# Linear attention: first products between the last features, head parities in turn in banks of their own, first weight split after the last exponential

### What does this kernel compute?

```python
def _phi(x, proj):
    return jax.nn.elu(x @ proj) + 1.0
h = _ln(x, g1, beta1)
q = _phi((h @ wq).reshape(b, s, H, DH), proj)      # H = 16 heads of DH = 64
k = _phi((h @ wk).reshape(b, s, H, DH), proj)
v = (h @ wv).reshape(b, s, H, DH)
def step(carry, qkv_t):                            # along the tokens
    kv, ksum = carry
    q_t, k_t, v_t = qkv_t
    kv = kv + k_t[..., :, None] * v_t[..., None, :]
    ksum = ksum + k_t
    num = jnp.einsum('bhd,bhde->bhe', q_t, kv)
    den = jnp.einsum('bhd,bhd->bh', q_t, ksum) + 1e-06
    return ((kv, ksum), num / den[..., None])
...
x = x + jnp.moveaxis(outs, 0, 1).reshape(b, s, H * DH) @ wo
```

### Which lines change?

`weights` becomes a pair of head parities: the product for the upper and for the lower 64 partitions are issued in turn, each into a bank of its own (`weights_bank`: six different banks for the first six groups, then two). The first pair is issued ahead of the last `features`, and waits for 12 features only. VectorE masks it ahead of the last feature, and its order after that is changed to suit. `projected` waits for each half of its operand and weight. On ScalarE the split of the first weight moves behind the loop that holds the last scores and the last exponential; on VectorE two of the first normalisations come later.

```diff
@@ -334,6 +334,10 @@
         TURN_BANK = [bank[0], bank[1], bank[4], bank[0]]
         assert NT == 4 and KD == 4 and V_ORDER[2 * NT - 2] == (NT - 1, 0)
 
+        def weights_bank(n):
+
+            return (bank[4], bank[5], bank[0], bank[1], bank[2], bank[3])[n] if n < 6 else bank[n % 2]
+
         def value_bank(b):
 
             return VB[b % 2] if b < B - 1 else TB[2]
@@ -659,11 +663,6 @@
                         upper_vectors(b // 2)
                 if 0 <= s - 6 < B * NKT:
                     upper_values((s - 6) // NKT, (s - 6) % NKT)
-                if s == NG_ALL - 2:
-                    act.wait_ge(pt_done, 2 * (B - 1))
-                    act.wait_ge(t_done, G * (B - 1))
-                    act.wait_ge(nat_lo_ready, NKT * (B - 1))
-                    split_w(0)
 
             def upper_turned(t):
 
@@ -683,6 +682,9 @@
                 nc.scalar.activation(v1[:, t, 8 * u:8 * (u + 1), 0:DH], V_BANK[n % 2][:, :].rearrange("p (h d) -> p h d", d=DH),
                                      ACT.Copy).then_inc(v_ready, 1)
 
+            act.wait_ge(s_step, NG_ALL)
+            act.wait_ge(nat_lo_ready, NKT * (B - 1))
+            split_w(0)
             upper_turned(0)
             act.wait_ge(nat_lo_ready, NKT * B)
             split_w(1)
@@ -1029,12 +1031,12 @@
                         residual(b // 2)
                         dve.wait_ge(x1_ready, b // 2 + 1)
                         first_stats(b // 2)
-                if s == NG_ALL - 1:
+                if s == NG_ALL:
                     dve.wait_ge(nat_lo_ready, NKT * (B - 1))
                     dve.wait_ge(t_done, G * (B - 1))
                     dve.wait_ge(vec_loaded, 32)
                     first_gained(0)
-                if s == NG_ALL:
+                if s == NG_ALL + 3:
                     first_gained(1)
             dve.wait_ge(s_step, NG_ALL)
             split_w(0)
@@ -1083,16 +1085,12 @@
                     negative(n - 1)
                 if n >= 1:
                     feature(n - 1)
-            negative(H - 1)
-            feature(H - 1)
-            dve.wait_ge(mask_ready, 1)
-            NG = 4 * NT
 
             def masked(n):
                 dve.wait_ge(a_done, n + 1)
                 if n >= 2:
                     dve.wait_ge(o_done, n - 1)
-                nc.vector.tensor_tensor(at[n % 2][:, :, :], bank[n % 3][:, :].rearrange("p (h q) -> p h q", h=4),
+                nc.vector.tensor_tensor(at[n % 2][:, :, :], weights_bank(n)[:, :].rearrange("p (h q) -> p h q", h=4),
                                         mask[:, :].unsqueeze(1).to_broadcast([P, 4, P]), ALU.mult).then_inc(a_ready, 1)
 
             def divided(n):
@@ -1117,19 +1115,38 @@
                 dve.wait_ge(ao_done, t + 1)
                 nc.vector.tensor_tensor(x1n[:, t, :], x1n[:, t, :], bank[3][:, :], ALU.add).then_inc(xa_ready, 1)
 
-            for t in range(NT):
-                for n in range(4 * t, 4 * t + 4):
-                    masked(n)
-                    if n % 4 >= 1:
-                        divided(n - 1)
-                    elif t >= 1:
-                        lower_oT(t - 1)
+            dve.wait_ge(mask_ready, 1)
+            masked(0)
+            masked(1)
+            negative(H - 1)
+            feature(H - 1)
+            divided(0)
+            masked(2)
+            divided(1)
+            masked(3)
+            divided(2)
+            masked(4)
+            divided(3)
+            masked(5)
+            for t in range(1, NT):
+                if t >= 2:
+                    masked(4 * t)
+                    masked(4 * t + 1)
+                    attended(t - 2)
+                lower_oT(t - 1)
+                if t >= 2:
+                    dve.wait_ge(xa_ready, t - 1)
+                    tile_stats(x1n, t - 2)
+                divided(4 * t)
+                divided(4 * t + 1)
+                masked(4 * t + 2)
+                masked(4 * t + 3)
+                divided(4 * t + 2)
                 divided(4 * t + 3)
-                if t >= 1:
-                    attended(t - 1)
-                    dve.wait_ge(xa_ready, t)
-                    tile_stats(x1n, t - 1)
+            attended(NT - 2)
             lower_oT(NT - 1)
+            dve.wait_ge(xa_ready, NT - 1)
+            tile_stats(x1n, NT - 2)
 
             dve.wait_ge(vec_loaded, 80)
             dve.wait_ge(oT_done, 2 * NT)
@@ -1538,6 +1555,32 @@
                 product(bank[2 + n % 2][:, :], [(proj2_hi[:, :], proj2_lo[:, :])], [(z_hi[n % 2][:, :], z_lo[n % 2][:, :])]).then_inc(f_done, 1)
 
             pe.wait_ge(proj_lo_ready, 1)
+            def weights(pair):
+
+                t, g = pair // 2, pair % 2
+                pe.wait_ge(phi_ready, 12 + 4 * g if t == 0 else H)
+                if pair >= 1:
+                    pe.wait_ge(a_ready, 2 * pair - (2 if pair == 2 else 0))
+                for m in range(4):
+                    for s in range(2):
+                        half = slice(DH * s, DH * (s + 1))
+                        k, q = (phi[i][half, 4 * g + m, t * P:(t + 1) * P] for i in (1, 0))
+                        mm = nc.tensor.matmul(weights_bank(2 * pair + s)[:, m * P:(m + 1) * P], k, q, start=True, stop=True)
+                        if m == 3:
+                            mm.then_inc(a_done, 1)
+
+            def weighted(n):
+
+                t, g, s = n // 4, n // 2 % 2, n % 2
+                pe.wait_ge(a_ready, n + 1)
+                if n >= 2:
+                    pe.wait_ge(o_ready, n - 1)
+                for m in range(4):
+                    head = 2 * (4 * g + m) + s
+                    mm = nc.tensor.matmul(bank[6 + n % 2][:, m * (DH + 1):(m + 1) * (DH + 1)], at[n % 2][:, m, :], v1[:, t, head, :],
+                                          start=True, stop=True)
+                mm.then_inc(o_done, 1)
+
             for n in range(H):
                 u = 2 + n // 4
                 if n % 4 == 0:
@@ -1547,32 +1590,11 @@
                 product(bank[n % 2][:, :], columns(u, n % 4), xT).then_inc(z_done, 1)
                 if n >= 1:
                     features(n - 1)
+            weights(0)
             features(H - 1)
             pe.wait_ge(fixed_ready, 2)
-            pe.wait_ge(phi_ready, H)
-
-            def weights(n):
-
-                t, g, s = n // 4, n // 2 % 2, n % 2
-                if n >= 3:
-                    pe.wait_ge(a_ready, n - 2)
-                half = slice(DH * s, DH * (s + 1))
-                for m in range(4):
-                    k, q = (phi[i][half, 4 * g + m, t * P:(t + 1) * P] for i in (1, 0))
-                    mm = nc.tensor.matmul(bank[n % 3][:, m * P:(m + 1) * P], k, q, start=True, stop=True)
-                mm.then_inc(a_done, 1)
-
...
+            weighted(0)
+            weighted(1)
 
             def heads_transposed(t):
                 pe.wait_ge(o_ready, 4 * t + 4)
@@ -1586,32 +1608,41 @@
 
             def projected(t, part):
 
+                pe.wait_ge(oT_lo_ready, 2 * t + 1 + part // 2)
                 if part == 0:
-                    pe.wait_ge(oT_lo_ready, 2 * t + 2)
                     pe.wait_ge(*lower(6))
-                    pe.wait_ge(*lower(7))
                     if t >= 1:
                         pe.wait_ge(xa_ready, t)
+                    if t == 0:
+                        pe.wait_ge(a_ready, 6)
+                if part == 2:
+                    pe.wait_ge(*lower(7))
                 some = slice(2 * part, 2 * part + 2)
                 mm = product(bank[3][:, :], [(oT_hi[:, k, :], oT_lo[:, k, :]) for k in range(HD // P)][some],
                              (rows(6) + rows(7))[some], part == 0, part == 3)
                 if part == 3:
                     mm.then_inc(ao_done, 1)
 
-
-            for t in range(NT):
-                weights(4 * t)
-                if t >= 1:
-                    heads_transposed(t - 1)
-                weights(4 * t + 1)
-                if t == 0:
-                    weights(2)
-                for i in range(4):
-                    weighted(4 * t + i)
-                    if t >= 1:
-                        projected(t - 1, i)
-                    if i < 2 and not t == i == 0:
-                        weights(4 * t + i + 2)
+            weights(1)
+            weights(2)
+            weighted(2)
+            weighted(3)
+            for t in range(1, NT):
+                if t == 1:
+                    weighted(4)
+                heads_transposed(t - 1)
+                if t > 1:
+                    weighted(4 * t)
+                weighted(4 * t + 1)
+                projected(t - 1, 0)
+                weights(2 * t + 1)
+                projected(t - 1, 1)
+                weighted(4 * t + 2)
+                projected(t - 1, 2)
+                weighted(4 * t + 3)
+                if t < NT - 1:
+                    weights(2 * t + 2)
+                projected(t - 1, 3)
             heads_transposed(NT - 1)
             for part in range(4):
                 projected(NT - 1, part)
```

(14 more changed lines are left out.)

### What did one profiled run look like?

How to read it: one execution, slowest core, us unless ns; L and a number is a source line. 1 busy time by engine, 2 the same in 40 slices (tenths; PEclk the granted TensorE clock), 3 DMA queues, 4 the chain that set the end, 5 groups by cost and what they waited for, 6 DMA issues and landing times.

```text
span 723.8 us, 9551 instructions
## 1 busy us (share of the span) xinstructions
PE 670.1 (93%) x3370; PEld 554.2 (77%) x3371; DVE 423.0 (58%) x688; ACT 372.8 (52%) x523; POOL 254.8 (35%) x172
## 2 busy tenths in 40 slices
PE   5979998989799999799978999969999999999994
PEld 4868887878577888788856888867788888888883
DVE  6666657666576356434566535556177272772775
ACT  4599988979653354210013335332286363863860
POOL 6088868868674224220000005016022020220224
PEclk9999999999989999657999999979999999999999
DMA  8434544440415221310016296213779483893835
GB/s 320 174 125 174 183 151 142 142 171 7 146 58 178 73 87 59 116 59 1 1 51 240 63 377 248 103 68 116 276 260 366 158 276 129 282 377 123 284 123 175
DMA packets 51844, 116.95 MB, mean 162 GB/s; under 512 B 5208, under 2 KB 5208, under 8 KB 48736
## 3 DMA queue, kind: packets, MB, share of 16 engines
q1 hardware_dynamic: 47360, 106.51, 42.1%
q10 hardware_dynamic: 3168, 5.77, 2.3%
q0 software_dynamic: 1280, 4.20, 1.8%
HBM read 102.31 MB, written 14.16 MB: 161 GB/s over the span
## 4 chain that ended last, share of the span: by engine, by line
PE 76%; DVE 8%; issue 6%; ACT 4%; DMA 3%; POOL 2%; SPq 1%; DVEq 0%; ACTq 0%; POOLq 0%
PE bank L1334 17%; PE bank L1335 17%; PE bank L1336 17%; PE bank L1348 4%; PE bank L1562 3%; PE bank L1573 3%; PE bank L1399 3%; PE bank L1400 3%; PE bank L1367 2%; PE bank L1368 2%; POOL slots_x L523 1%; PE bank L1719 1%; DMA w_raw<-in_L_attn_wv_dram 1%; DMA raw<-in_ctx_dram 1%; ACT nat_hi L580 1%
## 5 line engine op out<-in xcount | busy, mean ns | idle before, releaser
L462 POOL TENSOR_TENSOR nat_lo<-raw,nat_hi 128x512 fp32r<-128x512 f32 x104 | 134.1, 1312 | 53.0 <-ACT nat_hi L580 52.3
L511 POOL TENSOR_TENSOR e_lo<-e_raw,e_hi 128x2048 fp32r<-128x2048 f32 x9 | 41.6, 4621 | 228.5 <-ACT e_hi L741 228.5
L861 DVE TENSOR_TENSOR ct_lo<-bank,ct_hi 128x512 fp32r<-128x512 f32 x96 | 66.0, 689 | 42.6 <-ACT ct_hi L547 42.0
L1334 PE MATMUL bank<-w_hi,turned 128*128 128x512 f32 x176 | 70.1, 398 | 1.4 <-DVE turned L1252 1.4
L1335 PE MATMUL bank<-w_lo,turned 128*128 128x512 f32 x176 | 68.7, 390 | 0.0
L1336 PE MATMUL bank<-w_hi,turned 128*128 128x512 f32 x176 | 68.7, 390 | 0.0
L547 ACT ACTIVATE ct_hi<-bank 128x512 fp32r<-128x512 f32 x96 | 57.1, 596 | 19.0 <-PE bank L1348 17.0
L580 ACT ACTIVATE nat_hi<-raw 128x512 fp32r<-128x512 f32 x104 | 64.9, 628 | 0.0
L1334 PE MATMUL bank<-e_hi,turned 128*128 128x512 f32 x144 | 59.0, 409 | 1.5 <-issue 1.5
L484 POOL TENSOR_TENSOR w_lo<-w_raw,w_hi 128x2048 fp32r<-128x2048 f32 x8 | 36.8, 4600 | 62.9 <-ACT w_hi L633 62.9
L1348 PE MATMUL bank<-ident,raw 128*128 128x128 f32 x384 | 58.5, 277 | 0.2 <-DMA raw<-in_ctx_dram 0.2
(11 more groups left out here) (252 smaller groups left out, 1491.8 us busy)
## 6 DMA issues: line engine op xcount, KB each, us to landing
raw<-in_ctx_dram SPq DMA_DIRECT2D x24, 1024.0 KB, 5.0
w_raw<-in_L_ffn_w_dram SPq DMA_DIRECT2D x24, 1024.0 KB, 5.4
e_raw<-in_L_ffn_wo_dram SPq DMA_DIRECT2D x16, 1024.0 KB, 7.6
w_raw<-in_L_attn_w_dram SPq DMA_DIRECT2D x8, 1024.0 KB, 5.2
e_raw<-in_L_ffn_w_dram SPq DMA_DIRECT2D x8, 1024.0 KB, 7.9
slots_x<-zeros SPq DMA_DIRECT2D x1, 4096.0 KB, 16.9
slots_y<-zeros SPq DMA_DIRECT2D x1, 3840.0 KB, 26.2
vectors<-slots_x ACTq DMA_DIRECT2D x11, 256.0 KB, 5.2
```

The source lines that it names most:

```text
L462: nc.gpsimd.tensor_tensor(nat_lo[:, j, :], raw[b % 2][:, j, :], nat_hi[:, j, :].bitcast(f32), ALU.subtract).then_inc(nat_lo_ready, 1)
L511: nc.gpsimd.tensor_tensor(e_lo[j][:, :, :], e_raw[j][:, :, :], e_hi[j][:, :, :].bitcast(f32), ALU.subtract).then_inc(e_lo_ready[j], 1)
L861: nc.vector.tensor_tensor(ct_lo[:, n % CR, :], src, ct_hi[:, n % CR, :].bitcast(f32), ALU.subtract).then_inc(t_lo, 1)
L1334: nc.tensor.matmul(dst, lh, rh, start=first and k == 0, stop=False)
```

### How fast was the old version?

| what | us |
|---|---|
| median of 3 runs (lowest to highest) | 726.02 (723.41 to 727.51) |
| the profiled execution, its own time | 725.65 |
| span of the profile | 723.8 |
| TensorE busy (share of the span) | 670.1 (93%) |
| VectorE busy | 423.0 (58%) |
| ScalarE busy | 372.8 (52%) |
| GpSimd busy | 254.8 (35%) |

### What did the forecast say?

The prediction took TensorE, by its idle gaps and granted clock, to bound both changed places. Its terms, 6 + 18 + 4 = 28 us, gave 698 us, range 688 to 715, with a 0.91 chance of faster by over 0.5%.

### What happened to the run time?

The kernel now needs 3.5% less time.

| | before | changed |
|---|---|---|
| median, us (lowest to highest) | 726.76 (723.41 to 729.72), 4 runs | 701.07 (699.21 to 702.32), 4 runs |
| span of the profile, us | 723.8 | 700.6 |
| mean granted TensorE clock | 0.953 | 0.968 |
| TensorE busy, us | 670.1 | 651.6 |

The ratio is 0.9646, with a 95% interval of 0.9597 to 0.9695: 25.7 us less on the medians.

The account below looks back on a forecast made before the run.

Parts of the forecast that it names:

- the seam: Last turned context rows to first value product: splitting the weight behind the exponential closes TensorE's 5.27 us gap; 6 us gained.
- the clock and the wait in the attention: Attention tiles 0 and 1: the first pair fills the wait, the clock holds; 11.9, 4 and 2 us, together 18.
- the parities: Attention's first products: unlike halves issued in turn overlap by a third of the time; at most 5.8 us, 4 taken.
- only gaps of under 1 us would be left: Wait for the last features in the attention: the first pair fills it, leaving only gaps of under 1 us.
- The rest: Later work of the program: unchanged in length, it only moves forward.
- The forecast slower ending: Attention: tile 0's thin products drop the clock, low through tiles 2 and 3; 740 us, chance of slower 0.05.

### Why was the prediction right?

The forecast was 698 us (688 to 715), from 6 us at the seam, 18 us for the clock and the wait in the attention, and 4 us for the parities. The kernel took 701.07 us, and 699.20 when it was measured again.

The total is close partly by luck: the seam gave 3.4 us less than forecast and the parities, by an estimate from durations, up to 4.6 us more.

**Main cause: the low TensorE clock in the attention is gone.** The step said that the low clock came with TensorE's idle gap ahead of the first products, and that filling the gap would keep it at full. Shown for the order of the kernel before: with 12 unused matmuls added in the gap and nothing else, it took 711.08 us instead of 727.74, its granted clock stayed at 1.00, the upper of the two levels (2.4 GHz), and tile 1 took 15.0 us instead of 27.0. That is 16.7 us, where the whole change gave 25.7. The step had 16 us for the clock and 2 for the wait, and was right in kind and size. The Trainium skill, "TensorE: Matmul & The Clock Gate", section "What's actually happening", says that the gate sets the clock by how busy TensorE has lately been. The trace of the kernel before agrees in the gap, where the clock fell to 0.50; behind it the measurement decides, which has TensorE busy for 14.00 of 14.00 us and still at 0.50.

The filled gap is not the only thing that did it in the changed kernel. With the first pair put back behind the last features and all else as changed, the wait of 3.0 us was back and the clock fell in it, but it was low for some 14 us where the kernel before had some 40, and the kernel took 702.68 us, 1.6 to 3.5 more than the changed one. With the parities in blocks as well, the low clock again lasted some 14 us. So other parts of the change, the new order of the products or the new banks, shorten the low clock too, which the forecast did not have; which of them does it, and why, stays open.

The step was also too sure in one point. It said that only gaps of under 1 us would be left. TensorE still waits 1.42 us for VectorE's masks ahead of the first `weighted` product, because VectorE finishes the feature before the last one first. The clock held there in the changed kernel's first trace, was lost twice for about 3.5 us in its second, and for some 14 us in one trace of the changed kernel with its seam undone.

**Parities in turn: right in kind, too small in size.** From 24 matmuls in 4.08 us I took an overlap of a third, 4 us in all. In turn and in two banks, 16 matmuls take 1.09 us where 8 took 1.08: the second parity is free. The third was what two changes of parity save among three blocks: about 0.5 us for each change at the full clock (3 blocks of 1.09 us against the 2.23 that the three took with the gap filled, an estimate). Issued in turn, the parities overlap all the way. Against two blocks back to back, 1.64 us, that is 3.4 us of the kernel's time (704.50 to 701.07); against the kernel before, whose blocks stood apart in the later tiles, it is up to 8.6 us (8 pairs of 2.16 to 1.09, an estimate from these durations). The Trainium skill, "TensorE: Matmul & The Clock Gate", section "The mechanism", says that TensorE pulls a weight load ahead of running matmuls when the load's row group does not conflict with theirs. The 1.09 us fit this; how much of it is weight loads was not measured apart.

In the attention the changed kernel's first trace is 11.6 us shorter than that of the kernel before with its gap filled (81.9 to 70.3). The parities and the 3 us wait, now filled with useful work, add up to that, but neither was measured alone against it, nor was the new order of the tiles.

**The seam: right in kind, 6 us forecast, 2.6 us measured.** This term was too large. The idle wait of 5.3 us for the exponential is gone, and comes back when the split and VectorE's two first normalisations are put back. But the split, at 206.0 us on ScalarE, is followed by VectorE's lower half only at 211.0, behind a residual and its statistics, and the first value product waits 2.56 us for what VectorE does behind it. So one wait is traded for half of it, and one slow restart for another: the clock read 0.57 for 6.8 us behind the old wait, and reads 0.62 for 4.2 us behind the new one. With the split and the normalisations put back, the stretch from the seam to the last feature took 105.8 us again instead of 103.2, and the kernel 702.24 us.

**The rest moved forward unchanged,** as forecast: from the first Gelu to the end all traces show 333.9 to 335.3 us. The forecast slower ending, thin products that lose the clock and never get it back because two `projected` parts no longer stand in a row, did not come: where the clock was lost, it was back within 14 us. Its premise was misread, too. By its code, the kernel before had no two parts in a row either, other than in the last tile, and its clock came back at about 334.6 us all the same.

### What carries over to other kernels?

Where TensorE is fully busy and everything takes twice as long as the same work later on, look at the granted clock and then at the idle gap ahead of it: a gap of 3 us cost 16.5 us here in one order of the products, and 1.6 to 3.5 us in another. Whether the gap is the cause can be tried by filling it with matmuls that nobody reads, before any work is reordered. Put products with 64-partition operands in turn on the two halves, wherever they stand next to each other (here with two banks; one bank was not tried).

### What was not expected?

- A TensorE that is busy all the time need not get its full clock back: in the kernel before it was busy for 14.00 of 14.00 us from 305 to 319 us at 0.50. In the changed order, with the clock lost as well, it was back after about 14 us.
- The same 1.42 us wait lost the clock in one execution of a program and not in another.
- The work ahead of the seam, unchanged by any edit, took between 184.4 and 192.6 us in eight traces; two traces of the changed program alone had 192.6 and 185.6. The eight fall in two groups: five from 184.4 to 185.8 us and three from 191.7 to 192.6, and only the three late ones have a drop of the clock at about 163 us. They start their first turned context row 1.3 to 2.3 us later already (34.4 to 34.7 us against 32.4 to 33.1), ahead of any drop, so the clock is not the first cause; what is stays open. The clock was 1.00 from 40 to 184 us in the trace of before, and in the changed kernel's first trace it fell three times, for some 17 us in all, which at half speed is worth up to about 8.5 us (an estimate from the windows below). The three stretches, in windows of TensorE (busy time, PEclk, DMA):

```profile
40.00:48.00 8.00, 5.23 (x27) 0.79 0.46 142
110.00:130.00 20.00, 17.43 (x93) 0.83 0.33 112
160.00:175.00 15.00, 12.44 (x58) 0.77 0.23 79
```

A single pair of traces would have put 8.2 us of that on the change.
